# Page numbers given batch by batch, and the second layer's pages as one group

**Profile.** One profiled execution on the slowest core, in us unless ns is written; L12 is line 12 of the kernel. 1 busy time (PEld: TensorE's weight loads), 2 busy tenths in 40 slices (PEclk: granted clock), 3 DMA queues, 4 the chain that ended last, 5 costly groups with the idle time before them and its releaser, 6 DMA issues. The chain is left out here.

```text
span 1192.4 us, 23437 instructions
## 1 busy us (share of the span) xinstructions
PE 833.5 (70%) x7806; PEld 560.5 (47%) x7806; DVE 658.2 (55%) x1840; ACT 513.9 (43%) x999; POOL 435.0 (36%) x686
## 2 busy tenths in 40 slices
PE   4788886677997634489967678667787097657630
PEld 2455564445775411266733344233376086546530
DVE  3577675555442574465767688655354043445563
ACT  2256554344565412376656567344463043222200
POOL 3001101452002775240046322636625703445464
PEclk9599899777999755699978888867599589777965
DMA  6966646443752271458724432223158278654212
GB/s 141 248 151 181 155 125 157 121 106 100 185 158 64 62 169 38 83 145 217 171 57 94 82 76 43 73 59 89 50 160 270 86 228 266 194 166 121 67 45 57
DMA packets 123447, 150.85 MB, mean 127 GB/s; under 512 B 13603, under 2 KB 95553, under 8 KB 123329
## 3 DMA queue, kind: packets, MB, share of 16 engines
q1 hardware_dynamic: 111361, 127.56, 41.5%
q0 software_dynamic: 10240, 20.99, 6.4%
q10 hardware_dynamic: 1728, 0.79, 0.3%
HBM read 95.41 MB, written 55.07 MB: 126 GB/s over the span
## 5 line engine op out<-in xcount | busy, mean ns | idle before, releaser
L1347 DVE TENSOR_REDUCE mp<-pair_S 128x6 f32<-128x768 f32 (+1 forms) x256 | 278.6, 1088 | 189.3 <-PE pair_S L1130 116.8
L986 ACT ACTIVATE P<-pair_T 128x768 f32<-128x768 f32 (+1 forms) x256 | 234.4, 916 | 169.1 <-PE pair_T L1152 97.6
L924 POOL DMA_INDIRECT G<-yd,ypos x160 | 155.1, 970 | 111.9 <-DMA yd<-yb 46.6
L910 POOL DMA_INDIRECT xs<-X,ypos x160 | 155.9, 974 | 48.7 <-issue 46.2
L1130 PE MATMUL pair_S<-QK 48*128 48x256 bf16 (+1 forms) x1024 | 108.4, 290 | 59.1 <-DVE mp L1347 42.6
L1171 PE MATMUL bank_O<-P,V 128*18 128x256 f32 (+1 forms) x2048 | 136.8, 415 | 2.4 <-issue 1.5
L1152 PE MATMUL pair_T<-QK 51*128 51x256 bf16 (+1 forms) x1024 | 106.9, 287 | 42.0 <-ACT P L986 35.9
L861 POOL TENSOR_TENSOR rstd<-mv,half 128x2 f32<-128x2 f32 x48 | 10.0, 208 | 276.9 <-DVE mv L1396 275.1
L1171 PEld LDWEIGHTS bank_O<-P,V 128*18 128x18 f32 x2048 | 60.7, 111 | 63.5 <-issue 42.1
L1130 PEld LDWEIGHTS pair_S<-QK 48*128 48x128 bf16 x1024 | 43.0, 102 | 95.0 <-DVE mp L1347 58.1
L1152 PEld LDWEIGHTS pair_T<-QK 51*128 51x128 bf16 x1024 | 52.0, 102 | 66.2 <-ACT P L986 47.0
(11 more groups left out here) (170 smaller groups left out, 1530.2 us busy)
## 6 DMA issues: line engine op xcount, KB each, us to landing
QK<-wtab SPq DMA_DIRECT2D x76, 257.0 KB
yd<-yb SPq DMA_DIRECT2D x60, 256.0 KB
W<-w_in SPq DMA_DIRECT2D x46, 321.0 KB
stk<-parts SPq DMA_DIRECT2D x32, 384.0 KB
QK<-stk SPq DMA_DIRECT2D x64, 192.0 KB
xp<-xs SPq DMA_DIRECT2D x35, 256.0 KB, 3.7
xs<-zeros SPq DMA_DIRECT2D x17, 512.0 KB, 6.7
QK<-stk SPq DMA_DIRECT2D x64, 128.0 KB
```

Source lines behind the costliest of these rows:

```text
L910: pool.indirect_dma_start(xs[g % 2], bass.IndirectOffsetOnAxis(ypos[L][:, 2 * b + blk, k:k + 1], 0), X[:, 2 * b + blk, :], None).then_inc( ...
L924: pool.indirect_dma_start(G[i][:, blk, k, :], None, yd[g], bass.IndirectOffsetOnAxis(ypos[L][:, 2 * b + blk, k:k + 1], 0))\
L986: act.activation(P[:, i:i + 2, 0:n], pair["T"][:, :].rearrange("p (h c) -> p h c", h=2)[:, :, 0:n], ACT.Exp, scale=SCALE)\
L1347: dve.tensor_reduce(mp[:, a % 2, 0:n, :, 0, p].rearrange("p a r -> p r a"), S, AX.X, ALU.max, negate=True)\
```

**Starting point.**

| what | before |
|---|---|
| median of 3 runs | 1197.06 us (1196.97 to 1205.27) |
| profiled execution | 1194.33 us, its span 1192.4 us |
| PE, PEld busy | 833.5 us (70%), 560.5 us (47%) |
| DVE, ACT busy | 658.2 us (55%), 513.9 us (43%) |
| POOL busy | 435.0 us (36%) |
| moved by DMA | 150.85 MB, mean 127 GB/s |
| granted TensorE clock | 0.816 of full speed |

**Reference program.**

```python
x = layernorm(x + causal_attention0(x))          # 16 heads of 8
# first layer's experts
probs = softmax(x @ gate_w + gate_b); gates, idx = top_k(probs, 2)
x = layernorm(x + sum_k gates[k] * (relu(x @ w1[idx[k]] + b1) @ w2[idx[k]] + b2))
x = layernorm(x + attention1(x))
# second layer's experts
w, idx = top_k(softmax(x @ gate_w.T), 3); w /= sum(w)
expert_e(x) = (gelu(g) * xh * mult[e]) @ fc2_w[e].T + fc2_b[e]   # xh, g = x @ fc1_w[e].T + fc1_b[e]
x = layernorm(x + sum_k w[k] * expert_idx[k](x) + shared_expert(x))
```

**Change tried.** Pages are no longer counted at the end of a group. `route_rank` now gives out page numbers as experts begin them: when a batch takes an expert's rank over the end of its present page, the next free page number is taken, and the rows beyond the end jump there. So `route_pos` gives a row's final place, `ypos_mul` and `ypos_add` are gone, and a batch can be scattered behind its own routing. The second layer is one group of 16 batches with 62 pages; its page table goes out in two pieces, one behind batch 12 and one behind batch 16. A gather waits for the pages that its batch can have reached, not for the group's. The clearing of the first 12 pages of `xs` has a semaphore of its own. All due times in `PRM` are others, so every engine's order is another; they and the renamed buffers are left out here.

```diff
-GROUPS = ((8, 8), (10, 6))
+GROUPS = ((8, 8), (16,))
...
+def pages_begun(L, n):
+
+    return TOPK[L] * n * T // PAGE + EXPERTS[L] - 1
...
+TABLES = []
+for g_, (L_, _, n_) in enumerate(GROUP):
+    if n_ > 12:
+        TABLES += [(g_, 12, 0, TOPK[L_] * 12 * T // PAGE), (g_, n_, TOPK[L_] * 12 * T // PAGE, PAGES[g_])]
+    else:
+        TABLES.append((g_, n_, 0, PAGES[g_]))
 XS_PAGES = [max(PAGES[g] for g in range(len(GROUP)) if g % 2 == i) for i in range(2)]
 FILL = 4
+FIRST_FILLS = 3
...
+def reach(q):
+
+    g = group_of(q)
+    L, b0, _ = GROUP[g]
+    return min(PAGES[g], pages_begun(L, q % NB - b0 + 1))
+
+
+def chunks_for(q):
+
+    g, n = group_of(q), reach(q)
+    return [c for c, (k, j, _) in enumerate(CHUNK) if k == g and j < n]
...
-        add(t + rt[5], "DVE", 0.3, 0.1, "route_rank", a, after=[("ranks", a), ("route_rank", a - 1)], frees="N")
+        add(t + rt[5], "DVE", (1.35, 1.45)[L], 0.1, "route_rank", a, after=[("ranks", a), ("route_rank", a - 1)], frees="N")
...
+        g = group_of(a)
+        i = b - GROUP[g][1]
+        need = PAGES[g] if g else (FIRST_FILLS * FILL if pages_begun(L, i + 1) <= FIRST_FILLS * FILL else PAGES[g])
+        filled = [k for k, (j, lo, _) in enumerate(FILL_STEPS) if j == g % 2 and lo < need]
+        read = [("page_T", FIRST_PAGE[g - 1] - 1)] if g >= 2 else []
+        for j in range(2 * TOPK[L]):
+            add(t + PRM["scat"][2 * L] + PRM["scat"][2 * L + 1] * j, "POOL", 1.26, 2.5, "scatter", a, j // TOPK[L], j % TOPK[L],
+                after=[("route_pos", a), ("normalise", 0, a), ("clear_xs", filled[-1])] + read)
...
-            add(t + 2.5 + i, "POOL", 0.37, 0.1, "ypos_mul", q0 + i, after=[("table", g), ("ypos_add", q0 + i - 2)])
-            add(t + 3 + i, "DVE", 0.5, 0.1, "ypos_add", q0 + i, after=[("ypos_mul", q0 + i), ("route_pos", q0 + i)])
-            filled = [k for k, (j, lo, _) in enumerate(FILL_STEPS) if j == g % 2 and lo < PAGES[g]]
-            read = [("page_T", FIRST_PAGE[g - 1] - 1)] if g >= 2 else []
-            for j in range(2 * TOPK[L]):
-                add(t + PRM["scat"][0] + PRM["scat"][1] * (TOPK[L] * i + j / 2), "POOL", 1.26, 2.5, "scatter", q0 + i, j // TOPK[L], j % TOPK[L],
-                    after=[("ypos_add", q0 + i), ("normalise", 0, q0 + i), ("clear_xs", filled[-1])] + read)
...
-                        after=[("page_store", c) for c in first] + [("ypos_add", q), ("combine", q - RC, blk)])
+                        after=[("page_store", c) for c in chunks_for(q)] + [("route_pos", q), ("combine", q - RC, blk)])
...
-        def wait_stored(eng, g):
-            done = [y_slot(c)[0] for c, (k, _, _) in enumerate(CHUNK) if k <= g]
+        def wait_stored(eng, q):
+            last = chunks_for(q)[-1]
+            done = [y_slot(c)[0] for c in range(last + 1)]
             for i, stored in enumerate(y_stored):
-                eng.wait_ge(stored.sem, done.count(i) * DMA)
+                if i in done:
+                    eng.wait_ge(stored.sem, done.count(i) * DMA)
...
             def scatter(a, blk, k):
                 L, b = a // NB, a % NB
                 g = group_of(a)
-                if b == GROUP[g][1] and blk == 0 and k == 0:
-                    pool.wait_ge(xs_clear[g].sem, xs_filled(g) * DMA)
-                    if g >= 2:
-                        pool.wait_ge(pT_ps.sem, pT_ps.all(FIRST_PAGE[g - 1] - 1))
-                pool.wait_ge(yplaced.sem, yplaced.all(a))
+                if b == GROUP[g][1] and blk == 0 and k == 0 and g >= 2:
+                    pool.wait_ge(pT_ps.sem, pT_ps.all(FIRST_PAGE[g - 1] - 1))
+                if g % 2 == 0:
+                    pool.wait_ge(xs_clear_first.sem, FIRST_FILLS * DMA)
+                if g or pages_begun(L, b - GROUP[g][1] + 1) > FIRST_FILLS * FILL:
+                    for h in range(g % 2, g + 1, 2):
+                        pool.wait_ge(xs_clear[h].sem, xs_filled(h) * DMA)
+                pool.wait_ge(placed.sem, placed.all(a))
                 pool.wait_ge(normed[0].sem, normed[0].all(a))
-                pool.indirect_dma_start(xs[g % 2], bass.IndirectOffsetOnAxis(ypos[L][:, 2 * b + blk, k:k + 1], 0),
+                pool.indirect_dma_start(xs[g % 2][0:reach(a) * PAGE], bass.IndirectOffsetOnAxis(ypos[L][:, 2 * b + blk, k:k + 1], 0),
                                         X[:, 2 * b + blk, :], None).then_inc(scattered[g].sem, DMA)
 
             def gather(q, blk, k):
                 L, b = q // NB, q % NB
                 g = group_of(q)
-                if b == GROUP[g][1] and blk == 0 and k == 0:
-                    wait_stored(pool, g)
+                if blk == 0 and k == 0:
+                    wait_stored(pool, q)
...
             def route_rank(a):
                 L, b = a // NB, a % NB
                 n = EXPERTS[L]
-                g = group_of(a)
-                N = bank["N"]
+                t, m, u, j = rk[L][:, a % 4, :, :], over[:, 0, :, 0:n], over[:, 1, :, 0:n], jump[:, 0, 0:n]
                 dve.wait_ge(rank_ps.sem, rank_ps.all(a))
-                if b == GROUP[g][1]:
-                    before = cols[:, C_BASE:C_BASE + n]
+                if b == GROUP[group_of(a)][1]:
+                    last, end, total = cols[:, C_LAST:C_LAST + n], cols[:, C_END:C_END + n], 0.0
                 else:
-                    before = count[L][:, b - 1, :]
+                    last, end, total = rk[L][:, (a - 1) % 4, 2, :], ends[L][:, b - 1, :], begun[:, (a - 1) % 2, n - 1:n]
                     dve.wait_ge(ranked.sem, ranked.all(a - 1))
                 if a >= 4:
                     dve.wait_ge(posmul.sem, posmul.all(a - 4))
-                dve.tensor_tensor(rk[L][:, a % 4, :, :], N[:, 0:2 * n].rearrange("p (c e) -> p c e", c=2),
-                                  before.unsqueeze(1).broadcast_to((D, 2, n)), ALU.add).then_inc(ranked.sem, 1)
-                dve.tensor_tensor(count[L][:, b, :], N[:, 2 * n:3 * n], before, ALU.add).then_inc(ranked.sem, 1)
+                dve.tensor_tensor(t, bank["N"][:, 0:3 * n].rearrange("p (c e) -> p c e", c=3),
+                                  last.unsqueeze(1).broadcast_to((D, 3, n)), ALU.add).then_inc(ranked.sem, 1)
+                dve.wait_ge(ranked.sem, ranked.at(a, 1))
+                dve.tensor_tensor(m, t, end.unsqueeze(1).broadcast_to((D, 3, n)), ALU.is_ge).then_inc(ranked.sem, 1)
+                dve.wait_ge(ranked.sem, ranked.at(a, 2))
+                dve.tensor_tensor_scan(begun[:, a % 2, 0:n], m[:, 2, :], zeros[:, 0:n], total, ALU.add, ALU.add)\
+                    .then_inc(ranked.sem, 1)
+                dve.wait_ge(ranked.sem, ranked.at(a, 3))
+                dve.scalar_tensor_tensor(out=j, in0=begun[:, a % 2, 0:n], scalar=float(PAGE), in1=end,
+                                         op0=ALU.mult, op1=ALU.subtract).then_inc(ranked.sem, 1)
+                dve.wait_ge(ranked.sem, ranked.at(a, 4))
+                dve.scalar_tensor_tensor(out=u, in0=j.unsqueeze(1).broadcast_to((D, 3, n)), scalar=float(-PAGE), in1=m,
+                                         op0=ALU.add, op1=ALU.mult).then_inc(ranked.sem, 1)
+                dve.tensor_tensor(jump[:, 1, 0:n], j, m[:, 2, :], ALU.mult).then_inc(ranked.sem, 1)
+                dve.wait_ge(ranked.sem, ranked.at(a, 5))
+                dve.tensor_tensor(t, t, u, ALU.add).then_inc(ranked.sem, 1)
+                dve.wait_ge(ranked.sem, ranked.at(a, 6))
+                dve.tensor_tensor(ends[L][:, b, :], end, jump[:, 1, 0:n], ALU.add).then_inc(ranked.sem, 1)
...
             def route_pos(a):
                 L, b = a // NB, a % NB
                 dve.wait_ge(posmul.sem, posmul.all(a))
-                dve.tensor_reduce(pos[L][:, 2 * b:2 * b + 2, :], eqr[L][:, a % 4, :, :, :], AX.X, ALU.add)\
-                    .then_inc(placed.sem, 1)
-
-            def ypos_add(q):
...
-            def table(g):
...
-                sig = tabled
-                c = count[L][:, b0 + nb - 1, :]
+                o = owner[:, 0:nb * n]
                 dve.wait_ge(ranked.sem, ranked.all(L * NB + b0 + nb - 1))
-                dve.tensor_tensor(thr[:, 0:n, 0:nb], c.unsqueeze(2).broadcast_to((D, n, nb)),
-                                  cols[:, C_THR:C_THR + nb].unsqueeze(1).broadcast_to((D, n, nb)), ALU.is_gt)\
-                    .then_inc(sig.sem, 1)
-                dve.wait_ge(sig.sem, sig.at(g, 1))
...
-                tri = cols[:, C_TRI:C_TRI + E1 * E1].rearrange("p (a b) -> p a b", a=E1)
-                dve.tensor_tensor(cbt[:, 0:n, 0:n], tri[:, 0:n, 0:n], nbk[:, g, 0:n].unsqueeze(1).broadcast_to((D, n, n)),
-                                  ALU.mult).then_inc(sig.sem, 1)
...
-                dve.tensor_scalar(tabi[:, g:g + 1], ej[:, g, :], float(n - 1), None, ALU.min).then_inc(sig.sem, 1)
...
+                dve.scalar_tensor_tensor(out=o.rearrange("p (b e) -> p b e", e=n), in0=ends[L][:, b0:b0 + nb, :],
+                                         scalar=cols[:, C_J:C_J + 1], in1=cols[:, C_IOTA:C_IOTA + n].unsqueeze(1).broadcast_to((D, nb, n)),
```

(124 more changed lines are left out.)

24 lines of the change are left out of this document (2 added, 22 removed), and 16 rows, old and new, of the table PRM.

**Effect.** Run time went down by 10.8%.

| what | before | changed |
|---|---|---|
| median | 1198.95 us (1196.97 to 1205.27, 4 runs) | 1080.56 us (1069.88 to 1091.52, 4 runs) |
| ratio | 1 | 0.8922, 95% interval 0.8868 to 0.8976 |
| span of the profiled execution | 1192.4 us | 1084.7 us |

The kernel is 118 us faster by the medians, and just outside the stated range (1085 to 1172). A second trace of it (span 1053.4 us) is set beside the first wherever a stage is weighed.

What follows compares the result with a forecast made beforehand. Behind the last routing, 292 us were bound in turn by POOL's scatters, then pages and shared experts, then a tail of gathers, combines and norms: 1197 - 44 - 7 - 8 - 25 + 10 = 1123 us, range 1085 to 1172.

Steps and rivals of the forecast that it cites:

- Only the last batch's six scatters stay behind the last routing: Behind the last routing: 36 scatters take 52 us, the last batch's six about 8 us, so 44 us leave the path.
- 62 pages behind the last routing where 66 were finished after 900 us: Second layer's page stage: 62 pages instead of 66, at 1.8 us of PE each, save 7 us.
- Attention gives up the ten pages: Last attention batches: ten pages no longer run inside them, giving up to 18 us, counted as 8 us.
- Gathers within a batch's reach shorten the tail: Behind the last page: about one batch's six gathers stay instead of six batches', counted as 25 us of the tail.
- Ten us put back for VectorE's rank operations and denser pages: Loss: five more small VectorE operations for each batch's ranks, and denser pages, cost 10 us.
- The rival in the forecast: Page stage: loads hold 62 pages to 4 us each, 248 us; end near 1200 to 1215; slower by over 1%: 0.05.

**Why the time fell by 118 us where 74 were forecast.**

The forecast looked at what follows 900 us in the kernel before and added up four gains and one loss. It called the direction and two of the mechanisms rightly and named the time too high.

- *Only the last batch's six scatters stay behind the last routing, so 44 us leave the path.* Right in kind: 46.7 us lay between the last batch's ranks and the last scatter before, 7.5 us after, a gain of 39.2. With all 96 scatters of the second layer held back instead, PE was busy 4.7 of 130 us while they ran at 1.37 us each, and the kernel took 1137.6 us.
- *62 pages behind the last routing where 66 were finished after 900 us, worth 7 us.* This step failed, with its sign: the stage from the last scatter to the last page's result grew from 166 to 188 us. Ten of the 66 pages were finished while the old scatters ran, so behind the last scatter there were 56 before and 62 after, at 3.0 us each both times (166/56 and 188/62). The scatter block was counted as dead time and its pages counted again. Nor is a price per page fixed: with all gathers of the second layer held behind the pages, the 62 took 135 us (2.2 us each), with PE busy 130.
- *Attention gives up the ten pages, 8 us.* This is the step that missed most. The last exp came 40 us earlier (74 in a second trace of the changed kernel) and the routing behind it was 10 to 12 us shorter. The forecast never looked at the first layer and so put the change there at nothing. There the old kernel scattered each group's rows in one block of 32 and gathered the first rows at 381 us, 6 us after the last of the group's 23 pages; the first exp of the second layer's attention came 76 us later, at 458, while PE was busy 37 of 78 us. In the changed kernel the gathers start at 306 us and the two attentions follow each other (24 us between the first exps of their neighbouring batches instead of 77). With the first layer's scatters alone held back, nothing else moved, two gaps of 62 and 65 us opened inside the attention and the kernel took 1110.2 us, 30 to 37 more. That shows what blocks cost, but not the old gap between the two attentions: there this kernel had 18 us, and its gathers began at 327 us. What that gap owes to the first-layer gathers' wait for all 23 pages was not tried alone. The order has its part too: the changed mechanism with the old due times had its last exp only 9 us earlier than the kernel before.
- *How a block of scatters stalls the others* was not in the forecast. 32 scatters in a row keep GpSimd for 40 us, and in both blocks of that run TensorE's signals came late: matmuls on record at 222.2 us released VectorE at 261.3. Over the changed kernel's first trace, where GpSimd had begun a scatter or gather in the 1.4 us before a matmul's end, TensorE's signal came over 1 us late in 146 of 351 cases; elsewhere in 4 of 814. Work behind the scatters in GpSimd's own queue waits as well: an inverse deviation whose input VectorE had written at 462.3 us ran at 501.8, behind the second block. The Trainium skill's "PSUM — Partial Sum Buffer", section "Engine vs sequencer instructions", calls the queues of ScalarE, VectorE and GpSimdE strict FIFO; the trace agrees for GpSimd, by this instruction. But in the first block VectorE went on 9 us before GpSimd did any other work, so GpSimd's queue did not make that gap. Why TensorE's signals are held back was not tried.
- *Gathers within a batch's reach shorten the tail, 25 us.* Right in kind, mis-sized: 75.4 us followed the last page's result before and 35.7 after, 39.7 less, because 16 gathers were left then instead of 39; the forecast had about six left. With gathers that wait for all pages, 96 were left, 154 us followed the last page and the kernel took 1125.8 us, 45 to 52 more: 119 us more tail, 58 us less for the pages.
- *Ten us put back for VectorE's rank operations and denser pages.* VectorE's busy time rose only from 658.2 to 661.9 us, and the pages took 3.0 us each as before: neither cost showed.

The main cause, then: page numbers known batch by batch let rows leave and return behind their own batch. That took the second layer's 39 us block of scatters off the end and left the tail 40 us shorter, against 22 us more for the pages; and it broke up the first layer's two blocks of scatters, which are worth 30 to 37 us under the new order. With the old due times the changed kernel took 1134.0 us, 58 less than the 1192.0 us of the kernel before beside it, and most of that lay behind the last exp (269 us instead of 325). The new due times are worth another 53 to 61 us in the changed kernel, most of it in the attention, but they are not a gain of their own: the old kernel with them took 1265.5 us, 74 more than it did. The two effects depend on each other, so no fixed shares of the 118 us can be given.

The rival in the forecast, pages held to 4 us each with no attention to hide behind and so 1200 us or more, did not come: they took 3.0 us.

Left open: what one group of 62 pages is worth against two of 44 and 32. With two groups again the kernel took 1111.8 us, but its order left 81 us between the groups' pages, so the 31 to 38 us more are not the pages' alone.

**What to carry to other kernels.**

Where one engine scatters and gathers for everybody, a block of such work can stall all the others, in the first stage as well as at the end: look for the gap in the other engines' windows, not in the block itself, and set the time at which an engine goes on beside the time at which what it waits for was on record as done. Here that pointed at TensorE's late signals and away from GpSimd's queue. When stages overlap, count the items that are left at the new mark, not the old one, and expect that work moved beside a stage slows that stage (58 us here) while it saves more elsewhere (119 us). A schedule and its mechanism are to be judged together.

**What was not expected of the hardware.**

While GpSimd scatters or gathers, TensorE's signals come late: by 39 us (222.5 to 261.3) in a block of 32 scatters, and over parts of the 188 us page stage that add up to 54.7 us, against none in the 135 us in which the same 62 pages ran with no gathers beside them. VectorE's and ScalarE's signals do not show it (3 and 1 over 1 us late in the changed kernel's first trace, against 150 of TensorE's). So scattering early does not make the scatters free: in the second layer it cost the attention about 35 us.

The changed kernel's times spread more than those of the kernel before: 1056 to 1092 us over eight runs, 3.3%, against 1185 to 1205 us over 18. Its two traces put their difference in the attention (last exp at 827.5 and 793.3 us, mean granted clock 0.848 and 0.876) and none in the 257 and 260 us behind it. Why the attention varies was not tried.

TensorE's granted clock was 0.98 over the 62 pages without gathers, while it was busy 130 of 135 us, and 0.88 over the same pages with gathers beside them, busy 145 of 193 us. In the gathering tail of 154 us, almost without matmuls, it was 0.50, the 1.2 GHz level.
